# A decoder layer on one core: maxima of the last block ahead of the seventh block's rests, and two projection parts behind the next pair's first scores

## The edit

In TensorE's list, projection part P(2, 1, 2) of the next pair moves from ahead of its first two scores to behind them, where P(2, 1, 3) already stands. In VectorE's list, X7 and the split CL11 of the next pair move ahead of the two rests of block 6, and WL0 (work in the first batch alone) moves behind X7. The tails and all other lists stay.

```diff
 PE_BODY = """
     S2 P000+ P001+ P002+ S3 P003+ P010+ M1- S4 P011+ P012+ P013+ P100+ S5 P101+ P102+ P103+ P110+ M0 S6 WC++
-    P111+ P112+ P113+ S7 P200+ P201+ P202+ P203+ P210+ P211+ P212+ S0+ S1+ P213+
+    P111+ P112+ P113+ S7 P200+ P201+ P202+ P203+ P210+ P211+ S0+ S1+ P212+ P213+
 """
 DVE_BODY = """
     X0 L70- L71- CL21 R0 X1 L00 L01 X2 R1 WL2+ L10 R2 X3 CL00+ L11 R3 OL1- X4 L20 L21 L30 L31 R4 CL01+
-    X5 L40 L41 R5 CL10+ X6 OL0 WC++ L50 L51 R6 WL0++ CL11+ L60 L61 X7 WL1++ R7 CL20+
+    X5 L40 L41 R5 CL10+ X6 OL0 WC++ L50 L51 R6 CL11+ X7 WL0++ L60 L61 R7 WL1++ CL20+
 """
```

## The program it belongs to

```python
def _L0_attn_ref(x, w_qkv, w_out):            # 16 heads of 64
    qkv = (x @ w_qkv).reshape(b, s, 3, HEADS, HEAD_DIM)
    q, k, v = (qkv[:, :, 0], qkv[:, :, 1], qkv[:, :, 2])
    scores = jnp.einsum('bqhd,bkhd->bhqk', q / scale, k)
    scores = jnp.where(causal_mask[None, None], scores, NEG)
    attn = jax.nn.softmax(scores, axis=-1)
    return jnp.einsum('bhqk,bkhd->bqhd', attn, v).reshape(b, s, HIDDEN) @ w_out
...
x = x + _L0_attn_ref(_layernorm(x, axis=-1), L0_attn_w_qkv, L0_attn_w_out)
x = x + _L0_xattn_ref(_layernorm(x, axis=-1), ctx_1024, L0_xattn_Wq, L0_xattn_bq, L0_xattn_Wk, L0_xattn_bk)
x = x + _L0_ffn_ref(_layernorm(x, axis=-1), L0_ffn_select_weight, L0_ffn_select_mean_diff, ...)
```

## Where the time went without the edit

| | before |
|---|---|
| time, median of 3 runs | 2646.89 us |
| the profiled execution: time / span | 2647.89 us / 2646.1 us |
| PE (matmul) busy | 2395.5 us, 91% |
| VectorE (DVE) busy | 1817.5 us, 69% |
| ScalarE (ACT) busy | 816.8 us, 31% |
| GpSimd (POOL) busy | 714.9 us, 27% |
| PE idle ahead of the scores (L624), all, and of that released by the exponentials (L803) | 122.3 us, 111.7 us |
| mean granted TensorE clock | 0.965 of full speed |
| chain that ended last | PE 59%, DVE 19%, DMA 8%, issue 7%, ACT 3%, POOL 3% |

### Profiler output for the unedited kernel

The page is one execution under the profiler, slowest core; times in us unless marked ns, Lnnn a source line. Parts: engine busy times, 40 slices in busy tenths (PEclk is TensorE's granted clock), DMA queues, the critical chain, the costliest instruction groups (busy, mean ns, idle before and its releaser), DMA issues.

```text
span 2646.1 us, 38038 instructions
## 1 busy us (share of the span) xinstructions
PE 2395.5 (91%) x14411; PEld 1175.0 (44%) x14411; DVE 1817.5 (69%) x3457; ACT 816.8 (31%) x1629; POOL 714.9 (27%) x981
## 2 busy tenths in 40 slices
PE   4888998799989999899998999979988999988996
PEld 1334443454544444454453444444444444445444
DVE  6677887657856777656866777765695767675566
ACT  2444333322123333321213333341221333342110
POOL 3332444124202222213412222212430222221220
PEclk9999999899989999999998999989998999999997
DMA  7687888866537767866745777686662676776543
GB/s 213 158 207 167 190 182 176 208 145 148 126 93 151 146 136 148 181 160 149 153 104 124 142 149 141 131 200 158 142 145 86 137 149 143 144 167 163 112 86 90
DMA packets 983131, 393.50 MB, mean 149 GB/s; under 512 B 936796, under 2 KB 946012, under 8 KB 982948
## 3 DMA queue, kind: packets, MB, share of 16 engines
q1 hardware_dynamic: 980356, 381.63, 65.9%
q10 hardware_dynamic: 2592, 9.44, 1.1%
HBM read 122.56 MB, written 33.55 MB: 59 GB/s over the span
## 4 chain that ended last, share of the span: by engine, by line
PE 59%; DVE 19%; DMA 8%; issue 7%; ACT 3%; POOL 3%; SPq 1%; ACTq 0%; POOLq 0%; DVEq 0%
PE ps_p L564 8%; PE ps_p L566 8%; PE ps_p L565 8%; DMA r<-pn 7%; PE ps_s L564 7%; PE ps_s L566 6%; PE ps_s L565 6%; PE ps_s L624 6%; PE ps_o L651 5%; DVE pn L885 5%; DVE peak L925 2%; ACT probs L803 2%; DVE bn L890 2%; PE ps_s L629 1%; POOL pn L1180 1%
## 5 line engine op out<-in xcount | busy, mean ns | idle before, releaser
L1180 POOL TENSOR_SCALAR pn<-probs,rden 128x640 f16<-128x640 f32 (+7 forms) x512 | 396.4, 787 | 1264.4 <-DVE rden L937 760.7
L803 ACT ACTIVATE probs<-ps_s,low,sizes 128x640 f32<-128x640 f32 (+7 forms) x512 | 421.2, 826 | 861.2 <-DVE low L928 750.9
L885 DVE SCALAR_TENSOR_TENSOR pn<-probs,rden,pn 128x640 f16<-128x640 f32 (+7 forms) x512 | 461.3, 937 | 153.9 <-POOL pn L1180 152.4
L564 PE MATMUL ps_p<-r,w 128*128 128x512 f16 x1344 | 515.7, 384 | 3.4 <-DVE qk L885 3.2
L565 PE MATMUL ps_p<-r,w 128*128 128x512 f16 x1344 | 515.1, 383 | 0.0
L566 PE MATMUL ps_p<-r,w 128*128 128x512 f16 x1344 | 514.8, 383 | 0.0
L624 PE MATMUL ps_s<-qk 64*128 64x512 f16 (+3 forms) x2304 | 243.3, 338 | 122.3 <-ACT probs L803 111.7
L925 DVE TENSOR_REDUCE peak<-ps_s 128x2 f32<-128x1280 f32 (+3 forms) x128 | 241.5, 1887 | 89.5 <-PE ps_s L629 86.5
L651 PE MATMUL ps_o<-r,vn 128*64 128x512 f16 (+3 forms) x2304 | 214.1, 343 | 35.4 <-issue 35.2
L624 PEld LDWEIGHTS ps_s<-qk 64*128 64x128 f16 x2304 | 91.6, 96 | 268.9 <-ACT probs L803 146.5
L566 PEld LDWEIGHTS ps_p<-r,w 128*128 128x128 f16 x1344 | 132.5, 99 | 162.2 <-issue 6.1
(11 more groups left out here) (191 smaller groups left out, 3523.5 us busy)
## 6 DMA issues: line engine op xcount, KB each, us to landing
w<-w_pairs SPq DMA_DIRECT2D x72, 512.0 KB, 4.0
r<-wo_pairs SPq DMA_DIRECT2D x16, 1024.0 KB, 6.2
w_raw<-in_x SPq DMA_DIRECT2D x32, 512.0 KB, 4.3
out<-r SPq DMA_DIRECT2D x32, 512.0 KB, 2.9
w_pairs<-w SPq DMA_DIRECT2D x24, 512.0 KB, 7.0
qk<-in_x SPq DMA_DIRECT2D x24, 512.0 KB, 4.5
w_raw<-in_ctx_t SPq DMA_DIRECT2D x16, 512.0 KB, 5.2
w_raw<-in_w_qkv ACTq DMA_DIRECT2D x12, 512.0 KB, 6.3
```

The source lines that it names most:

```text
L564: pe.matmul(ps, lh, rh, start=start and k == ks[0], stop=False)
L803: act.activation(probs_part(q, j, w), ps_s[:, j, scores(q)], ACT.Exp, bias=low[:, n % 2, i:i + 1], scale=sc(n), accum_out=den[:, n % 2, i: ...
L885: dve.scalar_tensor_tensor(out=to, in0=bank, scalar=scale, in1=rounded, op0=ALU.mult, op1=ALU.subtract).then_inc(ok, 1)
L1180: pool.tensor_scalar(to, src, scale, 1.0, ALU.mult, ALU.mult).then_inc(ok, 1)
```

## Timing with the edit

The kernel needs nearly the same time, 0.25% less.

The changed kernel takes 2638.93 us (median of 20 runs, 2629.5 to 2646.64) against 2645.39 us before (20 runs, 2640.41 to 2650.19). The ratio is 0.9975, 95% interval 0.9966 to 0.9985: 6.5 us faster, a quarter of the 27 us forecast.

A forecast was written before the change was run, and what follows sets the result against it. The prediction took TensorE (busy 91% of the span) as the bound, with only its stalls round the scores to win. Later batches 16 us plus batch 0 14 us made 30 us, to 2617 us, shaded by 3 to 2620 us; range 2602 to 2638.

The forecast's parts named there:

- Later batches: the stall ahead of block 4's scores would go, and that ahead of block 7's would stay, 0.75 us a pair: Later batches, TensorE: the 0.57 us stall before block 4's scores goes, the 0.80 us before block 7's stays; 0.75 us a pair.
- The rests of block 7 and their transpose would come 1.4 us earlier: Later batches: block 7's rests end about 1.4 us earlier; its 4.84 us transpose starts earlier with them, less some 0.4 us.
- 21 pairs, 16 us: Later batches: the gain of 0.75 us a pair, counted over 21 pairs, makes 16 us.
- Batch 0: 2.4 us a pair, 6 pairs, 14 us: Batch 0: VectorE wins 1.36 us + 0.31 us of waiting and up to 1.3 us of slowing; about 14 us over 6 pairs.
- the maxima moved ahead of the rests: VectorE, later batches: block 7's maxima before block 6's rests (2.95 us) let ScalarE's exponentials end some 2.5 us earlier.
- 0.2 us a pair to the second projection part behind the first scores: TensorE, later batches: the second part behind the scores hides about 0.2 us more ahead of block 2.
- The slower rival: Later block 6 transpose and weight load delay block 7's beyond 1.4 us; 0.5 us slip in 27 pairs, 2660 us; slower 0.05.
- shaded the sum by 3 us: Whole kernel: 3 us taken off the 30 us gain, since a freed wait is often taken up by the next.

## Afterwards

### Why the prediction was wrong

The direction was right and the time was outside the range: forecast 2620 us (2602 to 2638), measured 2638.93 us, 6.5 us faster and not 27.

- **Later batches: the stall ahead of block 4's scores would go, and that ahead of block 7's would stay, 0.75 us a pair.** Right. The stall of 0.57 us vanished, the 0.80 us stayed, and most pairs take 46.5 us and not 47.2.
- **The rests of block 7 and their transpose would come 1.4 us earlier.** Right in the later batches: 13.1 us after the scores of block 7 instead of 14.6 us. The later transpose of block 6 and the weight load did not push it back there.
- **21 pairs, 16 us.** Too many. Three batches have 18 full periods of this kind. The turn from pair 6 to pair 7 won nothing (50.8, 49.0 and 48.5 us before; 49.7, 49.5 and 50.0 us after). Measured: 11.3 us.
- **Batch 0: 2.4 us a pair, 6 pairs, 14 us.** This is the step that failed. The forecast counted what VectorE would win up to the next first maxima: its wait for the exponentials of block 7, a short wait for GpSimd, and faster rests. Those waits did shrink: VectorE's waits for exponentials fell by 10.7 us and TensorE's by 14.1 us between 80 and 512 us (that the latter equals the forecast's 14 us is chance, as the forecast got there by another sum). But the sum ended at the next first maxima, as if all behind them would move along. Behind them stand two waits for the transpose of block 7: that of TensorE's multiplication by the values, and, over GpSimd's rounding, that of VectorE ahead of the rest of block 1. TensorE's waits ahead of the multiplications rose from 15.2 to 35.5 us, and VectorE's ahead of that rest from 17.0 to 29.4 us over six pairs. The forecast had followed this very chain in the later batches and left it out in batch 0. Batch 0 ended 3.6 us later in the profile, where two kernels with the old order in batch 0 (the one before, and the one with the change in the later batches alone) differ by 2.7 us: it won nothing.

**The main cause.** In batch 0 the transpose of block 7 lands too late for what was won ahead of it to count. From the transpose of block 6 the queue runs over two weight stores of 0.5 MB each to the transpose of block 7, on DMA engines that are full (share 1.08 before, 1.13 after, in the pair shown). The change puts the rests of block 6, and so the start of this path, behind the maxima of block 7 (a weight rest and the split CL11 stood ahead of them before, too), and issues the transpose of block 7 earlier: of the 4.7 to 6.6 us of room between the stores and this transpose, 0.1 to 2.5 us are left. So it was issued 2.1 us earlier, counted from the block 4 maxima, and landed 0.7 us later: with the same stores ahead of it, 10.2 us passed from its issue to its landing, and 7.4 us in the kernel before. With the two stores moved behind the transposes and the change left as it is, the kernel took 2626.77 us, 12.2 us less than the changed kernel; with every store of the batch written twice it took 2681.68 us, 42.8 us more. From the issue to the landing of block 7's transpose 7.9, 10.2 and 15.0 us passed with 0, 1 and 2 MB of stores ahead of it (means of six pairs). The same move of the stores in the kernel before the change gave 2650.91 us, ratio 1.0009 (0.9992 to 1.0026), no gain: only together with the change are the stores seen to cost time.

The stores are not all of it. With them out of the way, batch 0 came 6.0 us earlier than in the kernel before, by one profile each, where the forecast had 14 us. TensorE's waits ahead of the multiplications were 20.6 us there, still above the 15.2 us before. What held back the other 8 us is open. The granted clock over 80 to 480 us was 0.95 before, 0.94 after and 0.95 with the stores moved; how much of the times it makes, no run tries.

**Each half alone.** The forecast gave most of the later batches' gain to the maxima moved ahead of the rests, and 0.2 us a pair to the second projection part behind the first scores. The halves can't be priced apart: with TensorE's part alone the ratio was 0.9983 (0.9964 to 1.0002), with VectorE's part alone 0.9999 (0.9979 to 1.0019), and in both the stall ahead of block 4 stayed at about 0.5 us. In batch 0 it was VectorE's part that lengthened the wait ahead of the multiplications by the values: 25.3 us with it alone, 9.9 us with TensorE's part alone.

**The slower rival.** The forecast's strongest way to a slower end was the crowding of the transpose of block 7 by the later transpose of block 6 and a weight load, in all 27 pairs. The crowding was the right mechanism, placed too widely and without the stores: in the later batches it took nothing, and in batch 0, where stores are added, the gain was gone. A slower end was given a chance of 0.05; a count of the transfers between the two transposes in batch 0 would have given the crowding a term of the sum.

The forecast had also shaded the sum by 3 us for waits that are taken up again. That was the right thought with no row behind it: the 14 us of batch 0 was the term to shade.

**What stays open.** The run with the change in the later batches alone took 2634.95 us, 4 us under the changed kernel, within its interval, so that batch 0 lost something by the change is not shown, only that it won nothing. The times of single places in a batch come from one profile of each kernel. The three copies of the tail behind batches 0 to 2 differ by up to 5 us between profiles (the third took 301.1 us at a granted clock of 0.95 before and 295.9 us at 0.97 after), and no run tries that.

### What to carry to other kernels

Follow a freed wait to the next wait on the same engine, and ask what that one hangs on; here it was a transfer that the same change had crowded: what goes ahead of it started later, and it was itself issued sooner. Before moving a step that feeds a DMA queue, list what else is in that queue up to the transfer that someone waits for, with its bytes, and keep large transfers that nobody waits for soon (stores) behind it. Two things that meet at one wait may have to be moved together: here each alone gave no clear gain.

### What the runs showed of the hardware

- On full DMA engines plain stores ahead of a transpose delay its landing: with 0, 1 and 2 MB of stores between two transposes, 15.6, 18.2 and 23.0 us passed from the issue of the first to the start that waits for the second (means of six pairs). That is 2.6 and 4.8 us for a MB, where the 223 to 264 GB/s of two such stretches would make it 4.0 to 4.7 us, an estimate. Single pairs differ widely: the first of them gave 14.5, 22.0 and 30.3 us.
- The row of a transpose on the SyncE queue grows with what is ahead in it: for the transpose of block 7 it lasted 4.90 us in a pair of the later batches, and in batch 0 (one same pair) 5.57 us before, 9.39 us after and 13.46 us with the stores doubled. With the stores moved behind, that pair still took 8.46 us, but the mean of six pairs fell from 6.8 to 5.8 us. The Trainium skill, "DMA: Bandwidth & Descriptors", section "Queues, rings and completion order", says that descriptors from one issuing engine are consumed in ring order on each DMA engine; these numbers, and the earlier landing once the stores were moved behind, agree.
- Longer waits of TensorE came with a lower granted clock: 0.91 over 80 to 480 us with the stores doubled, 0.94 in the changed kernel, between full and half of the full speed in turns (2.4 and 1.2 GHz).
